# One GpSimd product with C for two neighbouring steps of a selective scan

### What does this kernel compute?

```python
A = -jnp.exp(A_logs)
def step(h, t):
    u_t, d_t, b_t, c_t = t
    h = jnp.exp(d_t[..., None] * A) * h + (d_t * u_t)[..., None] * b_t[:, :, None, :]
    return (h, jnp.einsum('bkdn,bkn->bkd', h, c_t))
h0 = jnp.zeros((Bb, 4, D, N), x.dtype)
_, ys = jax.lax.scan(step, h0, (tm(xs), tm(delta), tm(Bmat), tm(Cmat)))
```

### What was edited?

Products of an even step and the odd step behind it become one instruction of 128x2048 elements, issued in the odd step. `crep` becomes one tensor with four slots, so that two neighbouring slots can be read at once. The one instruction waits for the scan of the odd step and for the sum that reads the later of its two `hc` slots, and signals both products when it ends. `make_low` moves from behind step 2 to behind step 3, and `make_du` from behind step 18 to behind step 17. The copy of the scan's last column into `carry` stands ahead of the product as before.

```diff
-LOW_AT, LOG_AT, DELTA_AT, DU_AT = 2, 7, 11, 18
+LOW_AT, LOG_AT, DELTA_AT, DU_AT = 3, 7, 11, 17
...
-        crep = [sb(f"crep{k}", [P, CH]) for k in range(4)]
+        crep = sb("crep", [P, 4, CH])
...
                 def unit(U, d, parity, c):
-                    for i in range(STEPS):
+                    for i in range(1, STEPS, 2):
                         s = U * STEPS + i
                         quarter, pair, g = place(i)
-                        if i % 2 == 0:
-                            pool.wait_ge(scan_done, s + 2)
-                            if c is not None:
-                                end = 0 if d else CH - 1
-                                k = i % HRING
-                                pool.tensor_copy(carry[:, ds(c * STEPS + (STEPS + i), 2)],
-                                                 h[:, k:k + 2, end:end + 1].rearrange("p a n -> p (a n)"))
-                        slot = pair % 4
+                        k = (i - 1) % HRING
+                        pool.wait_ge(scan_done, s + 1)
+                        if c is not None:
+                            end = 0 if d else CH - 1
+                            pool.tensor_copy(carry[:, ds(c * STEPS + (STEPS + i - 1), 2)],
+                                             h[:, k:k + 2, end:end + 1].rearrange("p a n -> p (a n)"))
+                        slot = (pair - 1) % 4
                         if g == 0:
-                            pool.wait_ge(crep_loaded[slot], U * 64 + (quarter // 2 * 32 + 32))
+                            for j in range(2):
+                                pool.wait_ge(crep_loaded[slot + j], U * 64 + (quarter // 2 * 32 + 32))
                         pool.wait_ge(ysum_done, s + (1 + YLAG + DG - HRING))
-                        pool.tensor_tensor(hc[:, i % HRING, :], h[:, i % HRING, :], crep[slot][:, :], ALU.mult).then_inc(prod_done, 1)
+                        pool.tensor_tensor(hc[:, k:k + 2, :], h[:, k:k + 2, :], crep[:, slot:slot + 2, :], ALU.mult).then_inc(prod_done, 2)
```

More of the change, by code:

```diff
@@ L160, in load_rep @@
                         row = dram[name][ds(q, 1), n0 + n, ds(t0, CH)].broadcast_to([QD, CH])
-                        sp.dma_start(dst[n * QD:(n + 1) * QD, :], row).then_inc(signal, 16)
+                        sp.dma_start(dst[n * QD:(n + 1) * QD], row).then_inc(signal, 16)
                 def load_quarter(k, q, t0):
@@ L166, in load_quarter @@
                         slot = 2 * (k % 2) + j
-                        load_rep(crep[slot], "c", q, (2 * k + j) * QN, t0, crep_loaded[slot])
-                    load_rep(brep[k % 2], "b", q, (2 * k + 1) * QN, t0, brep_loaded[k % 2])
+                        load_rep(crep[:, slot, :], "c", q, (2 * k + j) * QN, t0, crep_loaded[slot])
+                    load_rep(brep[k % 2][:, :], "b", q, (2 * k + 1) * QN, t0, brep_loaded[k % 2])
                 def store_delta(i):
```

### Where does the old version spend its time?

How to read it: one execution, slowest core, us unless ns; L and a number is a source line. 1 busy time by engine, 2 the same in 40 slices (tenths; PEclk the granted TensorE clock), 3 DMA queues, 4 the chain that set the end, 5 groups by cost and what they waited for, 6 DMA issues and landing times. The chain is left out here.

```text
span 9865.6 us, 120676 instructions
## 1 busy us (share of the span) xinstructions
PE 7484.2 (76%) x32028; PEld 3371.0 (34%) x32028; DVE 8060.9 (82%) x6373; ACT 6141.1 (62%) x10208; POOL 6202.4 (63%) x3274
## 2 busy tenths in 40 slices
PE   8996777878778788787877834489678886767777
PEld 2332334434334343343433411133234443222332
DVE  8895799999999999999999946677479998776555
ACT  2222888888888888888888822211289897102544
POOL 2222899999999999999999932100189998000000
PEclk9998899999999999999999966699889998877777
DMA  2323455555556555565555666410245656120000
GB/s 54 85 63 92 117 138 140 150 138 149 140 138 152 137 146 146 134 155 135 143 146 140 151 150 164 101 30 27 65 117 139 156 141 166 45 58 17 13 14 19
DMA packets 378816, 1087.46 MB, mean 110 GB/s; under 512 B 91864, under 2 KB 94581, under 8 KB 372931
## 3 DMA queue, kind: packets, MB, share of 16 engines
q1 hardware_dynamic: 368836, 1019.76, 41.4%
q0 software_dynamic: 6880, 52.35, 2.1%
q10 hardware_dynamic: 2688, 11.02, 0.4%
HBM read 857.33 MB, written 225.53 MB: 110 GB/s over the span
## 5 line engine op out<-in xcount | busy, mean ns | idle before, releaser
L596 POOL TENSOR_TENSOR scan_hc<-scan_h,scan_crep 128x1024 f32<-128x1024 f32 x1920 | 4514.4, 2376 | 70.4 <-PE scan_ps_y L300 63.3
L541 DVE TENSOR_TENSOR_SCAN scan_h<-scan_dA,scan_carry,scan_ps_b 128x1024 f32<-128x1024 f32 x1536 | 3536.5, 2336 | 340.2 <-PE scan_ps_b L292 88.1
L398 ACT ACTIVATE scan_dA<-scan_drep,scan_rates 128x1024 f32<-128x1024 f32 x1928 | 2205.5, 1144 | 712.5 <-DVE scan_h L541 702.6
L300 PE MATMUL scan_ps_y<-scan_hc,scan_sel 128*64 128x512 f32 x7712 | 2089.8, 621 | 2.8 <-POOL scan_hc L596 2.7
L439 ACT ACTIVATE scan_outer<-scan_duT,scan_bT 128x192 f32<-128x192 f32 x5168 | 1970.1, 441 | 0.1
L292 PE MATMUL scan_ps_b<-scan_ident,scan_duT 128*128 128x128 f32 x7696 | 1058.8, 281 | 845.1 <-DVE scan_h L541 845.1
L292 PEld LDWEIGHTS scan_ps_b<-scan_ident,scan_duT 128*128 128x128 f32 x7696 | 831.6, 142 | 1490.7 <-DVE scan_h L541 1465.1
L292 PE MATMUL scan_ps_b<-scan_ident,scan_outer 128*128 128x128 f32 x7696 | 1063.4, 282 | 249.4 <-DVE scan_h L541 149.0
L533 DVE TENSOR_TENSOR scan_ps_b<-scan_ps_b,scan_brep 128x1024 f32<-128x1024 f32 x960 | 1159.0, 1207 | 18.4 <-PE scan_ps_b L292 17.0
L292 PEld LDWEIGHTS scan_ps_b<-scan_ident,scan_outer 128*128 128x128 f32 x7696 | 834.3, 142 | 964.6 <-DVE scan_h L541 542.4
L541 DVE TENSOR_TENSOR_SCAN scan_h<-scan_dA,scan_ps_b 128x1024 f32<-128x1024 f32 x384 | 861.1, 2276 | 128.5 <-PE scan_ps_b L292 88.5
(11 more groups left out here) (210 smaller groups left out, 8356.9 us busy)
## 6 DMA issues: line engine op xcount, KB each, us to landing
scan_crep<-scratch_c SPq DMA_DIRECT2D x1296, 256.0 KB, 4.9
scan_brep<-scratch_b SPq DMA_DIRECT2D x648, 256.0 KB, 6.0
scan_drep<-scratch_delta SPq DMA_DIRECT2D x492, 256.0 KB, 7.7
scratch_y<-scan_ysb SPq DMA_DIRECT2D x164, 384.0 KB, 4.5
scan_xu<-scratch_xc SPq DMA_DIRECT2D x84, 512.0 KB, 6.6
scratch_delta<-scan_delta SPq DMA_DIRECT2D x84, 512.0 KB, 6.5
scan_xu<-scratch_xc SPq DMA_DIRECT2D x168, 128.0 KB, 7.2
scratch_delta<-scan_delta SPq DMA_DIRECT2D x168, 128.0 KB, 6.6
```

The costliest lines, as they stand in the source:

```text
L300: last = pe.matmul(ps_y[k * QD:(k + 1) * QD, g, :], sel[:, :], hc[:, i % HRING, k * MM:(k + 1) * MM], start=(pair == 0), stop=(pair == 2 * ...
L398: act.activation(dA[:, i % ARING, :], drep[parity][g][:, :], ACT.Exp, scale=rates[parity][:, col:col + 1]).then_inc(exp_done, 1)
L541: dve.tensor_tensor_scan(h[:, i % HRING, step], dA[:, i % ARING, step], ps_b[:, i % 2, step], start, ALU.mult, ALU.add).then_inc(scan_done, 1)
L596: pool.tensor_tensor(hc[:, i % HRING, :], h[:, i % HRING, :], crep[slot][:, :], ALU.mult).then_inc(prod_done, 1)
```

### What were the times without the change?

| | |
|---|---|
| time, median of 3 | 9870.58 us (9869.93 to 9875.45) |
| profiled execution, its time | 9867.12 us |
| its span | 9865.6 us |
| VectorE busy | 8060.9 us (82%) |
| GpSimd busy | 6202.4 us (63%) |
| TensorE matmuls busy | 7484.2 us (76%) |
| ScalarE busy | 6141.1 us (62%) |
| 2000 to 4000 us, inside the first scan: GpSimd, VectorE, TensorE, ScalarE busy | 1950.54, 1884.70, 1594.25, 1734.11 us |
| there, granted TensorE clock | 0.99 |
| there, waits of VectorE's scan for GpSimd's product | 31.7 us in all, 40 times |
| there, waits of GpSimd's product for TensorE's sum | 15.2 us in all, 6 times |

### What was expected?

VectorE and GpSimd were taken to bound the scan units together. The path's 77 us plus about 6 us of overhang make a unit about 83.2 us instead of 73; 80 units add some 820 us: 10690 us (10420 to 10900).

### Faster or slower?

New time over old: 1.1009, so slower.

The changed kernel takes 10868.97 us (10862.35 to 10872.02) against 9870.89 us for the kernel before: a ratio of 1.1009, 95% interval 1.099 to 1.1028, or 998 us more. The profiled execution took 10872.02 us, its span is 10870.5 us.

A forecast was written before the change was run, and what follows sets the result against it.

The forecast's parts named there:

- The cause: Scan units: the double product waits for the sum freeing hc and signals only at its end, delaying the next even scan but one.
- The product's own time: GpSimd's merged product of 2048 elements: estimated 4.55 us, saving some 0.2 us per pair.
- the length of the path: From odd scan's end through sum, double product and signals 7.0 us, then 5.9 us to next odd end: 12.9 us per two pairs.
- two signals: Gaps between engines on the path from odd scan to the later even scan: about 0.1 us each.
- The 2.22 us: Time from the odd scan's end, about 3013.97 us, to the end of the sum freeing its hc slot, 3016.19 us.
- the four 3.46 us operations: GpSimd's four operations per unit: each overhangs its idle time by some 1.6 us, delaying scans about 6 us per unit.

### Why was the prediction right, and which terms were too small?

**The cause was as forecast.** The prediction said that the double product would have to wait for the sum that frees the later slot of hc, would signal only at its own end, and would so delay the next even scan but one; it gave 10690 us (10420 to 10900). Measured were 10868.97 us against 9870.89 us, a ratio of 1.1009. The main cause is that schedule and not the larger instruction: with two more slots of h, so that a scan needs the product of six steps before, the changed kernel with the same merged product took 9843.60 us, 0.3% faster than the kernel before. The loss of 998 us thus comes through VectorE's wait for a free slot of h. The sum's wait alone, put into the kernel before, cost 387 us (10263.19 us). The late signal without the sum's wait, which two more slots of hc in the changed kernel make vanish, cost 245 us net (10120.88 us). Together they cost more than these two added, as delays in series on one path can; the slack that each finds alone was not measured. The loss also appears without any merged instruction: the old two products, under the same wait and a joint signal, took 11290.71 us against 9874.94 us, though there two preparation operations a unit stand between the products and add to it.

**The product's own time was right.** Estimated 4.55 us for 2048 elements, measured 4.542 us. Merging saves 2 x 2374 - 4542 = 206 ns a pair. The Trainium skill, GPSIMD Engine Reference, section "3.1 Elementwise — side-by-side cycle accounting", gives 4497 ns for a `tensor_tensor` add of 2048 float32 elements; the trace's 4542 ns for a multiplication agrees within about 1%.

**The step that missed is the length of the path, in its signals.** A signal here is the gap between the end of an operation on one engine and the start of what waited for it on another. The prediction put 2.22 us from the odd scan's end to the sum's end, 4.55 us for the product and two signals of about 0.1 us each, 7.0 us in all, then 5.9 us to the next odd end: 12.9 us for two pairs of steps. One round of the changed kernel's trace has 2.22 us to the sum's end, 0.15 us from there to the product's start (3011.57 to 3011.72), 4.56 us of product and 0.24 us from its end to the scan's start (3016.28 to 3016.52), 7.17 us in all. Then come 3020.13 + 2.35 - 3016.52 = 5.96 us, together 13.13 us. So the two signals take 0.39 us instead of 0.2. The 2.22 us were themselves read 0.06 us too long, from a row of two scans cut in half: a scan by itself takes 2.35 us, which puts that odd scan's end at 3014.03 and leaves 2.16 us; in the round after, the fill took 1.16 us instead of 1.10. The difference of 0.23 us for two pairs is 0.115 us a pair, and if every pair ran like this one, 960 pairs would make about 110 us of the 178 us that the forecast was short. This is an estimate from one round: between 2000 and 4000 us a pair takes anything from 5.85 to 9.29 us.

**What is left of it, some 70 us, isn't settled.** At the pace of that round a unit would take 12 x 13.13 / 2 = 78.8 us, and it took 85.6, so 6.8 us a unit come from elsewhere, where the prediction put about 6 us for the four 3.46 us operations. They do delay scans as said (a scan waited 2.08 us at 3024.57 behind one of them). Two more things on the path are seen in the trace and weren't in the sum. TensorE's granted clock fell from 0.99 to 0.94 in the stretch from 2000 to 4000 us; at 2994.55 us an odd step's fill and its sum took 1.97 and 1.98 us instead of 1.09 and 1.08, and the double product waited 3.74 us. And TensorE is sometimes still at other work when the odd scan ends: its fill starts 0.28 us behind the scan on average, and 0.05 us where it is free. Filling the even steps twice to keep TensorE busy was meant to measure the clock; the odd fills were back at the length of before (280 ns a transpose, 281 before), but they started 0.59 us behind their scan on average, and the kernel took 10984.95 us, 116 us more than the change. So it doesn't say how much the clock costs.

**The moved preparation operations**, which the prediction left out, cost 15 us by themselves in the kernel before (9890.96 us): a small term, rightly left out.

### What carries over to other kernels?

Before two instructions are merged, write down for each half what it waits for and who waits for it: the merged one waits for the later input and gives the earlier output late, and both delays add up if they lie on one path. Here that turned 206 ns saved a pair into 998 us lost, and two more slots in the ring h, which VectorE writes and the merged product reads, took it all back. Keep other work from between two halves that are signalled together: where a 3.45 us operation stood there, a scan waited 3.27 us. Where a ring of four serves pairs, it holds only two of them: count slots in units of what is now signalled at once.

### What did the runs show of the hardware that was not expected?

The gap between an operation's end and the start of what waited for it differs by engine pair in the changed kernel's trace: 0.05 us from a scan on VectorE to TensorE's fill (3018.87 to 3018.92), 0.15 us from TensorE's sum to GpSimd's product (3011.57 to 3011.72), 0.24 us from GpSimd's product to VectorE's scan (3016.28 to 3016.52). Two scans in a row on VectorE take 4.58 us where one takes 2.35, so a row of two can't be cut in half to find the first one's end. TensorE's clock dropped to its lower level (1.2 GHz of 2.4) for single stretches in the changed kernel: at 3005.79 us, after TensorE had waited 2.84 us for a scan, a fill took 1.66 us and the sum behind it 1.98 us, against 1.09 and 1.08 us, and by 3010.49 us the sum was back at 1.08 us.
